# Gate logits of a Mamba and mixture-of-experts kernel: high and low parts in one stationary operand, four transposes for eight small matmuls

## What was changed

The high and low parts of the gate go into one stationary operand. `gate_two` has, for each half of the depth and each sequence, 64 columns: sequence 0 uses columns 0 to 7 (high) and 8 to 15 (low), sequence 1 columns 32 to 39 and 40 to 47, all others are zero. xt_hi and xt_lo of both sequences move over it into one bank: 8 matmuls onto 64 rows in place of 12 onto 128, and the product low x low, left out before, is now in it. One copy takes 64 rows to `lgt`. Four transposes (64 x 128 to 128 x 64) in place of eight matmuls turn both sequences' rows at once; ScalarE copies 256 columns to `lg_two`, and VectorE adds the high and low columns in a new first step of `route_count`. A pair has 32 uses of the stage banks instead of 33. The wait for the logits' copy ahead of the turn is dropped, since the wait for the use before last covers it, and TensorE increments a semaphore of its own there.

```diff
-STAGE_B, STAGE_C = 21, 12
+STAGE_B, STAGE_C = 20, 12
-B_LOGIT, B_BC, B_CT, B_LGT, B_BT, B_EXP, B_RANK = 0, 2, 5, 6, 7, 8, 20
-C_TRA, C_XA, C_XB, C_TRB = 21, 25, 27, 29
+B_LOGIT, B_BC, B_CT, B_LGT, B_BT, B_EXP, B_RANK = 0, 1, 4, 5, 6, 7, 19
+C_TRA, C_XA, C_XB, C_TRB = 20, 24, 26, 28
-ROUTE = 10
+ROUTE = 11
+HALF = 32
...
-            def logits(m, ab):
-                ps = stage.begin(m, STAGE, B_LOGIT + ab)
+            def logits(m):
+                ps = stage.begin(m, STAGE, B_LOGIT)
                 n = 0
                 for k in range(KD):
-                    for wi, xi in ((gate_hi, xt_hi), (gate_hi, xt_lo), (gate_lo, xt_hi)):
-                        ins = pe.matmul(ps[:, :], wi[:, k, :], xi[:, k, ab, :], start=(n == 0), stop=(n == 3 * KD - 1))
-                        n += 1
+                    for ab in range(2):
+                        for xi in (xt_hi, xt_lo):
+                            ins = pe.matmul(ps[0:2 * HALF, :], gate_two[:, k, ab, :], xi[:, k, ab, :],
+                                            start=(n == 0), stop=(n == 4 * KD - 1))
+                            n += 1
                 ins.then_inc(stage_full, 1)
...
             def turn_logits(m):
-                after(pe, stage_copied, m.count(STAGE, B_LOGIT + 2))
                 ps = stage.begin(m, STAGE, B_LGT)
-                for q in range(QB):
-                    ins = pe.matmul(ps[:, q * E:(q + 1) * E], lgt[:, q // KB, q % KB * P:(q % KB + 1) * P],
-                                    ident[0:E, 0:E], start=True, stop=True)
+                pass_waits(pe, pe_passed)
+                for j in range(KB):
+                    ins = pe.transpose(ps[:, j * 2 * HALF:(j + 1) * 2 * HALF], lgt[:, j * P:(j + 1) * P],
+                                       ident[0:2 * HALF, 0:2 * HALF])
                 ins.then_inc(stage_full, 1)
...
-                    for ab in range(2):
-                        staged(m, B_LOGIT + ab, lgt[:, ab, :], bank(m, B_LOGIT + ab)[0:E, :], ACT.Identity, bias=gb[:, :])
+                    staged(m, B_LOGIT, lgt[:, :], bank(m, B_LOGIT)[0:2 * HALF, :], ACT.Identity, bias=gb[:, :])
...
-                    staged(m, B_LGT, lg[:, :, :], bank(m, B_LGT)[:, 0:QB * E].rearrange("p (q e) -> p q e", e=E))
+                    staged(m, B_LGT, lg_two[:, :, :, :].rearrange("p j a e -> p (j a e)"), bank(m, B_LGT)[:, 0:QB * HALF])
...
                 wide = [P, QB, E]
+                ch.did(dve.tensor_tensor(lg[:, :, :].rearrange("p (a j) e -> p j a e", a=2), lg_two[:, :, :, 0:E],
+                                         lg_two[:, :, :, E:2 * E], ALU.add))
+                ch.last()
                 ch.did(dve.tensor_reduce(mx[:, :], lg[:, :, :], AX.X, ALU.max))
...
-            dve.memset(gate_hi[:, :, :].bitcast(F32), 0.0)
-            dve.memset(gate_lo[:, :, :].bitcast(F32), 0.0).then_inc(table_step, 1)
+            dve.memset(gate_two[:, :, :, :].bitcast(F32), 0.0).then_inc(table_step, 1)
             dve.wait_ge(small_loaded, 16 * 6)
             dve.wait_ge(table_step, 1)
-            dve.tensor_copy(gate_hi[:, :, 0:E], g_stage)
+            for ab in range(2):
+                dve.tensor_copy(gate_two[:, :, ab, ab * HALF:ab * HALF + E], g_stage)
```

More of the change, by code:

```diff
@@ L180, in mamba_moe @@
         res = sb("res", [P, QB, DM])
-        lgt = sb("lgt", [E, 2, L])
+        lgt = sb("lgt", [2 * HALF, L])
+        lg_two = sb("lg_two", [P, KB, 2, HALF])
         lg = sb("lg", [P, QB, E])
@@ L198, in mamba_moe @@
         wout_lo = sb("wout_lo", [P, CD, DM], F32R)
-        gate_hi = sb("gate_hi", [P, KD, P], F32R)
-        gate_lo = sb("gate_lo", [P, KD, P], F32R)
+        gate_two = sb("gate_two", [P, KD, 2, 2 * HALF], F32R)
         smap_r = sb("smap_r", [P, MAPS * P], F32R)
@@ L208, in mamba_moe @@
         a_neg = sb("a_neg", [P, DS])
-        gb = sb("gb", [E, 1])
+        gb = sb("gb", [2 * HALF, 1])
         proj_bank, stage_bank, yout_bank = (banks(n) for n in ("proj", "stage", "yout"))
@@ L269, in mamba_moe @@
         wout_split, y_gated, y_high = map(sem, ("wout_split", "y_gated", "y_high"))
-        dve_passed, pool_passed = map(sem, ("dve_passed", "pool_passed"))
+        dve_passed, pool_passed, pe_passed = map(sem, ("dve_passed", "pool_passed", "pe_passed"))
         a_exp = sem("a_exp")
@@ L552, in step @@
                 if do_ab:
-                    logits(m, 0), logits(m, 1)
+                    logits(m)
                 if do_cd:
@@ L1011, in _ @@
             ln_stats_of(Pair(0, 0))
-            dve.memset(gate_hi[:, :, :].bitcast(F32), 0.0)
-            dve.memset(gate_lo[:, :, :].bitcast(F32), 0.0).then_inc(table_step, 1)
+            dve.memset(gate_two[:, :, :, :].bitcast(F32), 0.0).then_inc(table_step, 1)
             dve.wait_ge(small_loaded, 16 * 6)
             dve.wait_ge(table_step, 1)
-            dve.tensor_copy(gate_hi[:, :, 0:E], g_stage)
+            for ab in range(2):
+                dve.tensor_copy(gate_two[:, :, ab, ab * HALF:ab * HALF + E], g_stage)
             dve.tensor_copy(base[:, :], base0).then_inc(table_step, 1)
             dve.wait_ge(table_step, 2)
-            dve.tensor_tensor(gate_lo[:, :, 0:E], g_stage, gate_hi[:, :, 0:E].bitcast(F32), ALU.subtract)
+            for ab in range(2):
+                dve.tensor_tensor(gate_two[:, :, ab, ab * HALF + E:ab * HALF + 2 * E], g_stage,
+                                  gate_two[:, :, ab, ab * HALF:ab * HALF + E].bitcast(F32), ALU.subtract)
             dve.wait_ge(a_exp, 1)
@@ L1206 @@
         "gate_w": np.asarray(L0_ffn_gate_w),
-        "gate_b": np.asarray(L0_ffn_gate_b)[:, None],
+        "gate_b": np.tile(np.pad(np.asarray(L0_ffn_gate_b), (0, 32 - E)), 2)[:, None],
         "ew": np.asarray(L0_ffn_expert_w),
```

## The program it belongs to

```python
logits = xt @ gate_w + gate_b            # 256 -> 8
sel = jnp.argmax(jax.nn.softmax(logits, axis=-1), axis=-1)
onehot = jax.nn.one_hot(sel, 8)
y_all = jnp.einsum('td,edh->eth', xt, expert_w) + expert_b[:, None, :]
out = jnp.einsum('te,eth->th', onehot, y_all)
```

## Baseline

| what | value |
|---|---|
| median of 3 runs | 1788.35 us (1788.26 to 1792.65) |
| profiled execution, device time | 1786.67 us |
| its span, first to last instruction | 1784.8 us |
| mean granted clock of TensorE | 0.96 of full |
| TensorE (PE) busy | 1629.3 us, 91% |
| VectorE (DVE) busy | 1210.2 us, 68% |
| ScalarE (ACT) busy | 711.7 us, 40% |
| GpSimd (POOL) busy | 483.2 us, 27% |

### Profiler output for the unedited kernel

One profiled execution on the slowest core, in us unless ns is written; L12 is line 12 of the kernel. 1 busy time (PEld: TensorE's weight loads), 2 busy tenths in 40 slices (PEclk: granted clock), 3 DMA queues, 4 the chain that ended last, 5 costly groups with the idle time before them and its releaser, 6 DMA issues. The chain is left out here.

```text
span 1784.8 us, 31537 instructions
## 1 busy us (share of the span) xinstructions
PE 1629.3 (91%) x9744; PEld 1285.5 (72%) x9745; DVE 1210.2 (68%) x2818; ACT 711.7 (40%) x1419; POOL 483.2 (27%) x483
## 2 busy tenths in 40 slices
PE   6799999999999999999999998999999996877776
PEld 5678787778777777778777877787878775666655
DVE  6767677767677676768586867676767665545544
ACT  4444444343544444444444444434343531222221
POOL 1302122121313131303040312112131307355665
PEclk9899999999999999999999999999999996988888
DMA  4000202020202020201111020202020205377775
GB/s 138 24 24 21 75 11 85 8 90 1 95 1 97 1 96 1 97 1 54 43 47 51 32 65 24 73 10 86 3 94 1 72 1 189 111 230 233 221 233 180
DMA packets 97501, 130.18 MB, mean 73 GB/s; under 512 B 12797, under 2 KB 83968, under 8 KB 97217
## 3 DMA queue, kind: packets, MB, share of 16 engines
q1 hardware_dynamic: 77664, 75.43, 14.1%
q0 software_dynamic: 19680, 52.79, 8.2%
HBM read 75.41 MB, written 53.81 MB: 72 GB/s over the span
## 5 line engine op out<-in xcount | busy, mean ns | idle before, releaser
L509 PE MATMUL yout<-gm,xct 128*128 128x512 f32 (+3 forms) x1024 | 285.1, 434 | 0.7 <-issue 0.7
L509 PEld LDWEIGHTS yout<-gm,xct 128*128 128x128 f32 x1024 | 180.9, 191 | 106.1 <-issue 63.2
L1121 POOL DMA_INDIRECT xs_dram<-xn,pos x128 | 126.6, 989 | 336.8 <-DVE pos L930 302.7
L790 DVE SCALAR_TENSOR_TENSOR xc<-proj,convs,xc 128x511 f32<-128x511 f32 (+2 forms) x192 | 143.8, 749 | 93.6 <-ACT xc L637 88.9
L790 DVE SCALAR_TENSOR_TENSOR xc<-yout,convs,xc 128x511 f32<-128x511 f32 (+2 forms) x192 | 143.7, 748 | 79.5 <-ACT xc L637 74.8
L1176 POOL DMA_INDIRECT out_x<-xc,pos x136 | 136.5, 1004 | 96.9 <-DVE pos L1092 57.0
L482 PEld LDWEIGHTS level<-fac 64*128 64x128 f32 x1792 | 114.4, 194 | 65.2 <-issue 65.2
L834 DVE SCALAR_TENSOR_TENSOR xc<-xc,convs,yout 128x512 f32<-128x512 f32 x128 | 95.6, 747 | 91.1 <-PE yout L509 88.4
L482 PE MATMUL level<-fac 64*128 64x64 f32 x1792 | 129.3, 285 | 24.9 <-DVE gm L822 24.9
L525 PE MATMUL yout<-wout_hi,gy_hi 128*128 128x256 f32 x512 | 149.9, 293 | 1.0 <-DVE res L850 0.9
L525 PE MATMUL yout<-wout_hi,gy_lo 128*128 128x256 f32 x512 | 148.1, 289 | 0.0
(11 more groups left out here) (176 smaller groups left out, 3575.2 us busy)
## 6 DMA issues: line engine op xcount, KB each, us to landing
xn<-xs_dram SPq DMA_DIRECT2D x136, 128.5 KB, 3.2
xc<-rs_dram SPq DMA_DIRECT2D x136, 128.0 KB, 3.2
xn<-in_x SPq DMA_DIRECT2D x16, 1024.0 KB, 7.8
res<-in_x SPq DMA_DIRECT2D x16, 1024.0 KB, 5.7
out_x<-xc,pos POOLq DMA_INDIRECT x136, 3.3
xs_dram<-xn,pos POOLq DMA_INDIRECT x128
rs_dram<-res,pos POOLq DMA_INDIRECT x128, 2.4
xc<-in_ew SPq DMA_DIRECT2D x1, 2048.0 KB, 18.7
```

The source lines that it names most:

```text
L509: ins = pe.matmul(ps[:, j * P:L], xct[:, j, c * P:(c + 1) * P], gm[:, ab, j * L:(j + 1) * L - j * P], start=(j == 0), stop=(j == KB - 1))
L790: ins = dve.scalar_tensor_tensor(out_c[:, s:L], unit_bank[u % 4][:, 0:L - s], convs[:, c, DC - 1 - s:DC - s], out_c[:, s:L], ALU.mult, ALU ...
L1121: pool.indirect_dma_start(dst, bass.IndirectOffsetOnAxis(ap=pos[pair.par][:, q:q + 1], axis=0), rows_sb[:, q, :], None).then_inc(sent, 16)
```

## Measured

Change in run time: -0.37%.

| | before | after |
|---|---|---|
| median | 1788.25 us (14 runs) | 1780.99 us (14 runs, 1777.74 to 1784.8) |
| ratio | | 0.9963, 95% interval 0.9954 to 0.9972 |
| profiled execution, device time | 1786.67 us | 1780.17 us |
| its span | 1784.8 us | 1778.3 us |
| mean granted clock of TensorE in it | 0.960 | 0.951 |

A forecast was written before the change was run, and what follows sets the result against it. TensorE's instruction order through the sixteen pairs was taken as the bound. Logits -14.8 and addition +2.1 made -12.7, clock +3: from 1786.67 to 1777.0, plus 1.7 for the median, 1778.7 us; range 1765 to 1790.

The forecast's parts named there:

- Logits: TensorE's logits matmuls: four of twelve fall away at 0.23 us each, 0.92 us a pair, 14.8 us in all.
- rival D: Logits matmuls onto 64 rows take longer than 0.231 us, nothing gained from 0.35 on: 1788 to 1791 us, chance 0.06.
- The turn: Transposing the logits on TensorE: 1.4 us a pair saved, hidden behind the softplus chain; gain 0, otherwise 22 us.
- The earlier copy of bt: Second exponent matmul may start 0.3 us earlier, but the third waits for ScalarE; 5 us if it passed through.
- The addition: VectorE's extra step before route_count's first reduction: costs 0.26 us in 8 pairs at full clock, 2.1 us.
- Sum at unchanged clock: Whole kernel: logits gain of 14.8 us less 2.1 us for VectorE's extra step, -12.7 us.
- The clock: TensorE's granted clock, halved around the exponents: two more pairs slowed, 3.6 us, rounded to +3 us; the uncertain term.
- struck pairs: Pair intervals below full clock: 1.8 us lost at clock 0.96, 1.1 at 0.98; two more expected.
- Rival A: The granted clock takes the gain back, 12 to 15 pairs slowed: 1784 to 1791 us, no change; chance 0.27.
- B: Hardly any pairs slowed by the clock, or the turned logits' saving partly passes: 1764 to 1770 us; chance 0.15.
- C: New waits at the transposes and exponents lengthen the half-clock stretch in every pair: slower, 1815 us; chance 0.04.

The follow-up runs named there:

- log12: The changed kernel with its first logits matmul issued five times, so 12 matmuls onto 64 rows instead of 8: 1791.83 us.
- turn8: The changed kernel with eight small matmuls (16 instructions) in place of the four transposes that turn the logits: 1781.11 us.
- turn_only: The kernel before with only four transposes in place of the eight small matmuls; twelve logits matmuls kept, no VectorE addition: 1790.93 us.
- no_add: The changed kernel without VectorE's addition of high and low columns, leaving out the gate's low part: 1778.81 us.
- run 11: Not a run: the text reads "in its profiled run 11 intervals are struck", where 11 counts turn8's intervals below full clock.
- fill5: The changed kernel with five 128x512 matmuls added ahead of the transposes, in TensorE's wait for bdt: 1772.88 us.
- moved2: The changed kernel with an early Exp, high and low parts of slices 0 and 1 ahead of softplus, high parts of 2 and 3 later: 1734.84 us.
- moved2_before: The kernel before with an early Exp, high and low parts of slices 0 and 1 ahead of softplus, those of 2 and 3 later: 1771.35 us.

## Review

### Why the prediction was right, and where it was off

The forecast of 1778.7 us (range 1765 to 1790) was 2.3 us below the 1780.99 measured: right in sign, and well inside its range. Point by point:

- Logits: forecast 0.92 us a pair. log12 shows 0.90 to 0.94. The distance of starts onto 64 rows is 0.229 us, which refutes rival D. The 215.7 ns that the Trainium skill has (TensorE: Matmul & The Clock Gate, Wait — 56ns, not 53.3ns?) would give 4 x 0.216 = 0.86, an estimate a little under what both kernels show.
- The turn: forecast a gain of 0, with new waits of about 1 and 0.5 us a pair for bdt and dta_lo. Measured 1.14 and 0.35. Neither turn8 nor turn_only shows any of the 22 us, and the 3.08 us from dta_lo's end to the fourth exponent stayed. The earlier copy of bt let the second exponent start at once (0.45 us behind the first instead of 0.62), and the third took that back, as forecast.
- The addition: forecast 0.26 us in pairs at full clock. The intervals show 0.17 (log12 against before) and 0.2 (no_add). The forecast applied it to 8 pairs; with only three of fourteen intervals at full clock there were fewer.
- Sum at unchanged clock: forecast -12.7 us. Full-clock intervals are 0.75 us shorter, 16 x 0.75 = 12.0.
- The clock: this is the mis-sized term, and that it came so near is partly luck. The forecast added two struck pairs and 3 us; the profiled run has three more, 11 against 8. From 12.0 to the 7.3 us measured, 4.7 us were given back. In the profiled run one sees where: the nine plain intervals are together 10.9 us shorter (837.2 to 826.3), the five with the loop's branch 2.1 us longer (470.7 to 472.8), since now they are all at 0.98 or 0.96 where four of them had been at full clock; and what follows the last dta_lo is 4.8 us longer (1784.8 - 1455.74 = 329.1, against 1778.3 - 1444.43 = 333.9). So the struck pairs, the forecast's term, took back only some 2 us: 14 intervals shorter by 0.77 us make 10.8, and 10.9 - 2.1 = 8.8 came. The larger part came where the forecast had no term. Of the 4.8 us, 2.9 lie ahead of the expert stage, whose first matmul (L593, now L596) starts 92.8 us after the last dta_lo instead of 89.9; the clock over the first 33 us of that is 0.87 instead of 0.91. The other 1.9 us lie in the expert stage itself, where the clock is 0.87 instead of 0.88. The forecast's reason, that waiting takes the place of small matmuls, isn't shown either: turn8 has those matmuls back and no waits there, and in its profiled run 11 intervals are struck all the same.
- Rival A (all gain taken back) had the right direction and too large a size; with 11 intervals below full clock against its 12 to 15 it was near. B needed fewer strikes. C, a longer stretch at half clock in every pair, did not come: 92.73 - 91.05 = 1.7 us is what a strike of 0.96 costs, 1.8 before.

What the forecast could not give, and what stays open, is how many pairs are struck. The count moved with every edit (1 to 12 of 14), also with those that only shift the pairs in time. Dense work in the stretch lowers it in fill5; what sets it otherwise is not shown.

### What to carry to other kernels

An instruction saved on the bounding engine is worth its distance of starts only if the next thing that engine waits for is not already due: set the end of the saved stretch beside the end of the chain next to it, here 0.13 us apart. Where a saving vanishes, shorten the chain and measure again; there may be a second wait behind the first, and the same edit was worth 7 us with both and 32 to 36 us with neither. A table load of ScalarE between a value and the Exp that uses it can be the cheapest part of such a chain to take out, 1.28 us here: one tiny Exp where ScalarE idles did it.

### What was not expected of the hardware

- Five extra matmuls of 512 columns a pair made the kernel 8.1 us faster (fill5), as the granted clock's mean rose from 0.949 to 0.966. So filling a wait of TensorE can save time though the chain that it waits for gets no shorter: full-clock intervals stayed as they were (91.04 us), and fewer fell below.
- The sixteen small instructions of turn8 in the same place did not do that to the same extent: 11 of 14 intervals below full clock in the profiled run, as with idling, and a mean of 0.953 over six runs (two of them at 0.957 and 0.958), though the profile counts TensorE busy throughout.
- With the change and both waits gone, the granted clock fell in 1 interval of 14 (moved2) instead of 8 to 11; without the change it still fell in 6 (moved2_before). Of the 46 us by which moved2 is below the changed kernel, 16 x 2.2 = 35 us are shorter full-clock intervals, and the clock accounts for at most the other 11.
